# A twelve-stage transformer kernel: layer norm applied by the scalar engine, weight and input halves made by GpSimd

## The chip, the cores and the metric

One core of a Trainium2 chip runs the whole program in one launch. The metric is the device time of one execution in microseconds (us), taken as the median of several runs. Five engines have their own in-order instruction queues and meet through semaphores: TensorE (PE: matmuls and transposes), VectorE (DVE), ScalarE (ACT: activation functions, copies out of the matmul banks), GpSimd (POOL) and SyncE (SP, which here issues transfers).

## The reference

A residual stream `x` of 2,048 tokens by 128 features goes through four layers, each an ffn, an attention and the same ffn again. Twelve times a layer norm over the features is followed by a stage that adds to `x`:

```python
def _layernorm(x, axis=-1, eps=1e-05):
    m = jnp.mean(x, axis=axis, keepdims=True)
    v = jnp.var(x, axis=axis, keepdims=True)
    return (x - m) / jnp.sqrt(v + eps)
...
    x = x + 0.5 * _L0_ffn_ref(_layernorm(x, axis=-1), ...)    # top-2 mixture of 8 experts
    x = x + _L0_attn_ref(_layernorm(x, axis=-1), ...)         # softmax attention, 16 heads
    x = x + 0.5 * _L0_ffn_ref(_layernorm(x, axis=-1), ...)
    x = x + 0.5 * _L1_ffn_ref(_layernorm(x, axis=-1), ...)    # gated, ternary weights
    x = x + _L1_attn_ref(_layernorm(x, axis=-1), ...)         # pooled keys
    x = x + 0.5 * _L1_ffn_ref(_layernorm(x, axis=-1), ...)
    x = x + 0.5 * _L2_ffn_ref(_layernorm(x, axis=-1), ...)    # experts choose tokens
    ...                                                       # L2 attention (linear), L2 ffn
    x = x + 0.5 * _L3_ffn_ref(_layernorm(x, axis=-1), ...)    # top-1 mixture of experts
    ...                                                       # L3 attention, L3 ffn
```

The two things that the change touches inside a stage are the gated ffn of layer 1 and the pooled keys, which have a layer norm of their own on top of the common one:

```python
    def _L1_ffn_ref(x, w1_w, w1_s, w2_w, w2_s, h1_w, h1_s, h2_w, h2_s, w3_w, w3_s):
        h = jax.nn.silu(_tlin(x, w1_w, w1_s)) * _tlin(x, w2_w, w2_s)
        h = jax.nn.gelu(_tlin(h, h1_w, h1_s), approximate=False)
        h = jax.nn.gelu(_tlin(h, h2_w, h2_s), approximate=False)
        return _tlin(h, w3_w, w3_s)
...
        h = _layer_norm(hidden_states, gamma, beta)             # L1 attention
        keys = jnp.einsum('bsd,ed->bse', h, Wk) + bk
        values = jnp.einsum('bsd,ed->bse', h, Wv) + bv
        key_att = jnp.einsum('bsd,ed->bse', keys, Wka) + bka
        keys_weight = jnp.exp(key_att / jnp.sqrt(jnp.asarray(d_model, h.dtype)))
        keys_weight = keys_weight / jnp.cumsum(keys_weight, axis=1)
        pooled_keys = jnp.cumsum(keys_weight * keys, axis=1)
        return pooled_keys * values
```

## The kernel before

The stream stays on the chip as `x`, 128 partitions by 16 tiles by 128 features, in four chunks of four tiles. The stages are numbered n = 0 to 11; the boundary behind stage n is m = n + 1, and a barrier of all five queues stands there. Each stage is written as one program for each engine.

The norm of the next stage begins inside the stage before. When a chunk c of `x` has its last addition, each engine's program comes to `finish_*(c)`. DVE takes mean and variance (`stats_dve`, L195 and L199). GpSimd adds eps and takes the power -0.5 (`stats_pool`, L205 and L208). DVE then writes the normed tiles `xn` (`apply_dve`, L213: four instructions of 128x128 a chunk), but does so one chunk later, in `finish_dve(c + 1)` or, for the last, in `begin_dve`. PE turns `xn` with four transposes (`features_pe`, L185), two chunks later in `finish_pe(c + 2)` or in `begin_pe`; ACT copies the result to `xT` (`features_act`, L240). What follows a boundary on an engine waits at the barrier; what stands in `finish_*` goes in between the stage's own work, in the order in which the program is written.

Products of full precision are made of three matmuls on halves of the numbers: a rounded high half and the rest. In the gated ffn of layer 1 the weights `w1`, `w2` (128x512 each) and `h1`, `h2` (128x2048 each) are halved at the end of the stage before: ACT casts the high half (L864), DVE subtracts it for the low half (L870), both when the stage comes to chunk 3. The four weights come by transfers that SP issues late in the stage before. In the last kind of ffn (L3) ACT and GpSimd halve the whole normed input, 128x2048, at the stage's start (L1831, L1954).

The first and third stages (L0 ffn) end with a sum over experts for each chunk, 16 matmuls at L524, called combine(c) below, whose result DVE adds to `x` (L749, L750). The second stage (L0 attention) is a chain of 128 steps: scores (L2267 and L2297 on PE), row maxima (L2482, DVE), exponentials (L2412, ACT), values (L2312, PE); a chunk of `x` becomes ready after every quarter of the steps, so three of the four `finish_*` stand among the steps. The gated ffn runs its chunks through up, h1, h2 and down projections, interleaved over the chunks (up of c + 2 right behind down of c), with six matmul banks that are used in turn, and ACT reads each of them: L967 (Silu), L978 (Gelu) and L988 (the last Gelu). L1 attention gets `xT` through DVE (L1110), which multiplies by gamma and adds beta.

Of the kernel before, what the change touches and what calls it, by code (L numbers as in the profile page):

```python
# [97 lines left out]
def build(nc, ins, out):  # L98
    ctx = ExitStack()
    with ctx:  # L100
# [23 lines left out]
        rs = sb("rs", [128, NT])  # L124
# [50 lines left out]
        var2, rstd2, xn2_set = (signal(n) for n in ("var2", "rstd2", "xn2_set"))  # L175
# [16 lines left out]
        def stats_dve(q, m, c, src, done):  # L192
            e = q.e
            for t in range(4 * c, 4 * c + 4):
                a = e.bn_stats(st[:, t, :], src[:, t, :])  # L195
# [4 lines left out]
            a.then_inc(*done.tick(m, c))  # L200

        def stats_pool(q, m, c, ready, done):
            e, r = q.e, rs[:, 4 * c:4 * c + 4]
            q.wait_ge(*ready.at(m, c))
            e.tensor_scalar(r, mv[:, 4 * c:4 * c + 4, 1], EPS, None, ALU.add).then_inc(*steppool.tick())  # L205
            q.wait_ge(*steppool.now())
            q.wait_ge(*const_in.at())
            e.tensor_tensor(r, r, cF("mhalf")[:, 4 * c:4 * c + 4], ALU.pow).then_inc(*done.tick(m, c))  # L208

        def apply_dve(q, m, c, src, dst, ready, done):  # L210
            q.wait_ge(*ready.at(m, c))
            for t in range(4 * c, 4 * c + 4):
                a = q.e.tensor_scalar(dst[:, t, :], src[:, t, :], mv[:, t, 0:1], rs[:, t:t + 1], ALU.subtract, ALU.mult)  # L213
            a.then_inc(*done.tick(m, c))

        def norm_dve(q, m, c):
            apply_dve(q, m, c, x, XN[m % 2], rstd, xn_set)
            if m == 4:
                n = XN[m % 2]
                if c > 0:  # L220
                    apply_dve(q, m, c - 1, n, n, rstd2, xn2_set)
                q.wait_ge(*xn_set.at(m, c))
                stats_dve(q, m, c, n, var2)

        def norm_pool(q, m, c):
            if m == 4:
                stats_pool(q, m, c, var2, rstd2)
# [14 lines left out]
        def finish_pe(q, m, c, stage, pre):  # L242
            if m < LAST:
                if c == 3:
                    pre.pe(q)
                if m != 4 and c >= 2:
                    features_pe(q, m, c - 2, stage)

        def finish_act(q, m, c, stage, pre):
            if m < LAST:  # L250
                if c == 3:
                    pre.act(q)
                if m != 4 and c >= 2:
                    features_act(q, m, c - 2, stage)
                    pre.halve_act(q, c - 2)

        def finish_dve(q, m, c, pre, ready=None):
            if m < LAST:
                if c == 3:
                    pre.dve(q)  # L260
                if c > 0:
                    norm_dve(q, m, c - 1)
                q.wait_ge(*(ready or xsum.at(m, c)))
                stats_dve(q, m, c, x, var)

        def finish_pool(q, m, c, pre):
            if m < LAST:
                if c == 3:
                    pre.pool(q)
                if c > 0:  # L270
                    norm_pool(q, m, c - 1)
                stats_pool(q, m, c, var, rstd)
                if c >= 2:
                    pre.halve_pool(q, c - 2)
# [6 lines left out]
        def begin_pe(q, m, stage, pre):  # L281
# [6 lines left out]
            for c in range(CHUNKS):  # L288
                if c >= 2:
# [9 lines left out]
        def begin_act(q, m, stage, pre):  # L299
            if m == 4:  # L300
                return
            for c in (2, 3):
                features_act(q, m, c, stage)
            pre.halve_act(q, 2)
# [5 lines left out]
        def begin_dve(q, m):  # L310
            norm_dve(q, m, 3)

        def begin_pool(q, m, pre):
            norm_pool(q, m, 3)
            for c in (2, 3):
# [70 lines left out]
        def l0_ffn(n, pre, prepare):  # L386
# [366 lines left out]
            def pool(q):  # L753
# [25 lines left out]
                for i in range(8):  # L779
# [10 lines left out]
                    high(i, 5)  # L790
                for c in range(CHUNKS):
# [50 lines left out]
        def pre_l1(m):  # L842
# [18 lines left out]
            def act(q):  # L861
# [4 lines left out]
            def dve(q):  # L866
                q.wait_ge(*pre_in[m % 2].at(m))
                for s in raw:
# [2003 lines left out]
```

## Time and profile before

| | us |
|---|---|
| median of 3 runs | 1928.36 (1923.52 to 1930.6) |
| the profiled execution, own time | 1929.26 |
| its span in the trace | 1927.4 |
| PE busy | 1578.5 (82%) |
| DVE busy | 1292.7 (67%) |
| ACT busy | 1008.6 (52%) |
| POOL busy | 563.6 (29%) |
| mean granted TensorE clock | 0.887 of full |

The busy shares are means over twelve stages with different limits, so they don't say what one boundary or one stage waits for; the timeline of that place does. In a timeline row the bracket tells how long the engine had been idle before the instruction and what ended the wait. A row of a group gives busy time and mean duration of all its instructions, and then the idle time just before them.

### The profile page before, as it was taken

To read this page: it belongs to the slowest core of one execution; us is meant where nothing else is said; L and a number is where in the kernel's file an instruction comes from. 1 tells how busy PE (TensorE), PEld (TensorE's weight loads), DVE (VectorE), ACT (ScalarE), POOL (GpSimd) and SP (SyncE) were. 2 spreads that over 40 slices of the span, in tenths; PEclk is the share of its full clock that TensorE was granted. 3 is DMA by queue.
4 is the path that set the end of the run, shared out by engine and by line. 5 is a ranking of instruction groups with operands and counts; after the bars stand their busy time and mean duration, and the time that the engine had idled before them with its cause. 6 is when DMAs were issued, how large, how long until landed. Compare 5 with 4: busy or idle time off the path is not lost.

```text
span 1927.4 us, 25626 instructions
## 1 busy us (share of the span) xinstructions
PE 1578.5 (82%) x9076; PEld 1065.9 (55%) x9076; DVE 1292.7 (67%) x3055; ACT 1008.6 (52%) x1774; POOL 563.6 (29%) x543
## 2 busy tenths in 40 slices
PE   4998499999699699748998976996893799995694
PEld 3776133322477478526887964986892222223693
DVE  5688378884588734494434966596783688874583
ACT  2553177778454355225436722761671378883372
POOL 3674100001387200123016637663205100002303
PEclk9999589989799799868998987996996699997797
DMA  4210814400121200011000010001561723300473
GB/s 148 60 52 14 141 23 50 50 1 1 59 82 38 66 1 1 12 50 45 1 1 11 1 42 3 2 1 46 171 186 35 171 36 47 50 1 2 140 217 92
DMA packets 113702, 103.64 MB, mean 54 GB/s; under 512 B 17654, under 2 KB 98630, under 8 KB 113352
## 3 DMA queue, kind: packets, MB, share of 16 engines
q1 hardware_dynamic: 110734, 97.02, 21.0%
q0 software_dynamic: 2048, 4.20, 0.7%
q8 instruction: 72, 1.18, 0.3%
q10 hardware_dynamic: 792, 0.79, 0.2%
q14 instruction: 56, 0.46, 0.1%
HBM read 88.21 MB, written 13.76 MB: 53 GB/s over the span
## 4 chain that ended last, share of the span: by engine, by line
PE 49%; DVE 29%; POOL 8%; issue 5%; ACT 4%; DMA 3%; another core or an unknown queue 1%; POOLq 1%; SPq 0%; DVEq 0%; ACTq 0%
PE bank L93 9%; PE bank L95 8%; PE bank L94 8%; PE bank L2297 5%; PE bank L2312 5%; PE bank L2267 4%; DVE x L1471 4%; DVE mx L2482 4%; DVE xn L213 3%; PE bank L2274 2%; DVE st L195 2%; DVE q L687 1%; POOL yg L1963 1%; PE bank L185 1%; DMA qq<-scratch 1%
## 5 line engine op out<-in xcount | busy, mean ns | idle before, releaser
L2482 DVE TENSOR_REDUCE mx<-bank 128x1 f32<-128x512 f32 (+1 forms) x512 | 323.6, 680 | 79.4 <-PE bank L2267 76.7
L2412 ACT ACTIVATE e<-bank 128x512 f32<-128x512 f32 x512 | 276.7, 596 | 63.9 <-PE bank L2297 60.8
L2297 PE MATMUL bank<-qq,kk 99*128 99x512 bf16 (+1 forms) x512 | 162.7, 398 | 2.3 <-ACT e L2412 1.8
L1487 POOL TENSOR_TENSOR midl<-mid,midh 128x512 fp32r<-128x512 f32 (+1 forms) x96 | 126.2, 1320 | 81.7 <-ACT midh L1407 81.6
L2549 POOL TENSOR_TENSOR osb<-ot,rc 128x128 f32<-128x128 f32 x32 | 13.0, 407 | 455.8 <-DVE rc L2507 455.8
L1011 DVE TENSOR_TENSOR hl<-q,hh 128x512 fp32r<-128x512 f32 x64 | 47.0, 734 | 126.1 <-ACT hh L981 104.1
L185 PE MATMUL bank<-cf,xn 128*128 128x128 f32 x192 | 43.4, 368 | 106.1 <-DVE xn L213 93.8
L205 POOL TENSOR_SCALAR rs<-mv 128x4 f32<-128x4 f32 x52 | 13.1, 253 | 392.1 <-DVE mv L199 392.0
L93 PE MATMUL bank<-wdh,midh 128*128 128x256 f32 (+1 forms) x384 | 111.6, 291 | 11.4 <-DVE x L1471 11.2
L240 ACT COPY xT<-bank 128x512 f32<-128x512 f32 x44 | 25.8, 586 | 179.4 <-PE bank L185 179.2
L2267 PE MATMUL bank<-qq,kk 72*128 72x512 bf16 x256 | 89.2, 424 | 25.2 <-DMA qq<-scratch 22.9
L95 PE MATMUL bank<-wdh,midl 128*128 128x256 f32 (+1 forms) x384 | 109.1, 284 | 0.0
L94 PE MATMUL bank<-wdl,midh 128*128 128x256 f32 (+1 forms) x384 | 108.9, 284 | 0.0
L2396 ACT CAST qq<-bank 3x512 bf16<-3x512 f32 (+1 forms) x128 | 74.0, 578 | 66.4 <-PE bank L2274 63.2
L95 PE MATMUL bank<-hh,h_l 128*128 128x512 f32 x256 | 100.3, 392 | 0.0
L1402 ACT ACTIVATE mid<-bank,bu 128x512 f32<-128x512 f32 (+1 forms) x96 | 65.9, 687 | 64.2 <-PE bank L95 57.0
L2297 PEld LDWEIGHTS bank<-qq,kk 99*128 99x128 bf16 (+1 forms) x512 | 32.4, 98 | 120.3 <-issue 59.8
L2267 PE MATMUL bank<-kk,qq 72*128 72x512 bf16 x256 | 86.7, 418 | 10.4 <-DMA kk<-scratch 10.4
L185 PEld LDWEIGHTS bank<-cf,xn 128*128 128x128 f32 x192 | 29.4, 188 | 115.5 <-issue 54.8
L588 ACT ACTIVATE q<-bank 128x512 f32<-128x512 f32 x96 | 57.3, 597 | 65.7 <-PE bank L95 64.0
L1963 POOL DMA_INDIRECT yg<-sorted_y,slot x32 | 31.0, 968 | 197.6 <-DMA sorted_y<-y 188.7
L1471 DVE SCALAR_TENSOR_TENSOR x<-ysb,gate,x 128x128 f32<-128x128 f32 x176 | 87.3, 570 | 0.1
(393 smaller groups left out, 4614.4 us busy)
## 6 DMA issues: line engine op xcount, KB each, us to landing
w<-in_L_ffn_W SPq DMA_DIRECT2D x30, 512.0 KB
w<-in_L_ffn_W SPq DMA_DIRECT2D x30, 256.0 KB
qq<-scratch SPq DMA_DIRECT2D x19, 384.0 KB
w<-in_L_ffn_w_kernel SPq DMA_DIRECT2D x16, 344.0 KB
w<-in_L_ffn_w_kernel SPq DMA_DIRECT2D x16, 320.0 KB
wo<-in_L_ffn_wo_kernel SPq DMA_DIRECT2D x16, 320.0 KB
w<-in_L_ffn_W SPq DMA_DIRECT2D x30, 128.0 KB
sorted_y<-y SPq DMA_DIRECT2D x30, 128.0 KB, 1.8
```

What stands on the lines that cost most here:

```text
L93: e.matmul(o, l[0], r[0], start=start, stop=False)
L94: e.matmul(o, l[0], r[1], start=False, stop=False)
L95: return e.matmul(o, l[1], r[0], start=False, stop=stop)
L185: return e.transpose(o, i, ident[0:p, 0:p] if i.dtype == F32 else identb[0:p, 0:p])
L1471: e.scalar_tensor_tensor(x[:, t, :], y[:, h * 128:h * 128 + 128], gate[:, t, 2 * g + h:2 * g + h + 1], x[:, t, :], ALU.mult, ALU.add).then ...
L1487: e.tensor_tensor(l[0:fn, o], mid[i % 2][0:fn, o], h[0:fn, o].bitcast(F32), ALU.subtract).then_inc(*l2_m_lo.tick(n, i, f))
L2267: e.matmul(p, l[:, qt * 128:(qt + 1) * 128], r, start=True, stop=True).then_inc(*at_a.tick(n, t, u, j))
L2297: e.matmul(b_bank(t, u, j), keys(kk[0:K], t, b)[:, k * 128:(k + 1) * 128], queries(qq[0:K], t, b), start=True, stop=True).then_inc(*at_b.t ...
L2312: a = e.matmul(bank[6][32 * b:32 * b + (32 if kind == 0 else 9), :], lv, er[half * 4 + b][:, j * 512:(j + 1) * 512], start=(k == 0), stop= ...
L2396: e.copy(queries(pieces[(t // 4) % 2][0][96:K], t, b), i_).then_inc(*at_mrow.tick(n, t, b))
L2412: e.activation(er[u][:, j * 512:(j + 1) * 512], b_bank(t, u, j), ACT.Exp, bias=0.0, scale=scale).then_inc(*at_e.tick(n, t, u, j))
L2482: e.tensor_reduce(mxa[t % 3][:, o:o + nkb], bank[place_a["a", t, u, j]].rearrange("p (k n) -> p k n", k=nkb), X, ALU.max).then_inc(*at_max ...
```

## The change

- The normed tiles are written by ACT (`apply_act`, `Identity` with a column for scale and one for bias) instead of DVE. The scale is `rs`; the bias is `nb` = -mean times `rs`: DVE makes -mean, GpSimd multiplies, one 128x4 instruction each for every chunk. `apply_act(c)` stands in `finish_act(c)` itself, no chunk later.
- Transposes and copies to `xT` move from two chunks later to one (`lag`), except at the boundary behind the second stage.
- The second norm of the pooled keys is not taken over the tiles any more: GpSimd works it into `rs` (five more 128x4 instructions a chunk at m = 4). ACT instead of DVE applies gamma and beta (`turn_act`).
- The halves of the gated ffn's weights are all made by GpSimd (`early`): behind the third stage ahead of that boundary's `finish_pool`, in L1 attention at chunks 1 and 3.
- The L3 ffn's input is halved chunk by chunk at the boundary ahead of it.

```diff
-        def norm_dve(q, m, c):
-            apply_dve(q, m, c, x, XN[m % 2], rstd, xn_set)
-            if m == 4:
...
+        def apply_act(q, m, c):
+            q.wait_ge(*rstd.at(m, c))
             for t in range(4 * c, 4 * c + 4):
-                a = q.e.tensor_scalar(dst[:, t, :], src[:, t, :], mv[:, t, 0:1], rs[:, t:t + 1], ALU.subtract, ALU.mult)
...
+                a = q.e.activation(XN[m % 2][:, t, :], x[:, t, :], ACT.Identity, bias=nb[:, t:t + 1], scale=rs[:, t:t + 1])
+            a.then_inc(*xn_set.tick(m, c))
+
+        def lag(m):
+
+            return 2 if m == 2 else 1
...
+            chain(e.tensor_scalar(rs[:, k], mv[:, k, 1], EPS, None, ALU.add))
+            chain(e.tensor_tensor(rs[:, k], rs[:, k], cF("mhalf")[:, k], ALU.pow))
+            if m == 4:
+                chain(e.tensor_tensor(sq[:, k], mv[:, k, 1], rs[:, k], ALU.mult))
+                chain(e.tensor_tensor(sq[:, k], sq[:, k], rs[:, k], ALU.mult))
+                chain(e.tensor_scalar(sq[:, k], sq[:, k], EPS, None, ALU.add))
+                chain(e.tensor_tensor(sq[:, k], sq[:, k], cF("mhalf")[:, k], ALU.pow))
+                chain(e.tensor_tensor(rs[:, k], rs[:, k], sq[:, k], ALU.mult))
+            q.wait_ge(*step.at("mean", m, c))
+            e.tensor_tensor(nb[:, k], nb[:, k], rs[:, k], ALU.mult).then_inc(*rstd.tick(m, c))
...
-                if m != 4 and c >= 2:
-                    features_act(q, m, c - 2, stage)
-                    pre.halve_act(q, c - 2)
+                if m != 4 and c >= lag(m):
+                    features_act(q, m, c - lag(m), stage)
+                apply_act(q, m, c)
+                if m != 4 and c >= lag(m):
+                    pre.halve_act(q, c - lag(m))
...
+                for k in range(4):
+                    nxt.early(q, k)
                 for c in range(CHUNKS):
                     finish_pool(q, m, c, nxt)
...
+            def early(q, k):
+                s = ("w1", "w2", "h1", "h2")[k]
                 q.wait_ge(*pre_in[m % 2].at(m))
-                for s in raw:
-                    q.e.copy(W[s][0], raw[s]).then_inc(*w_hi.tick(m, s))
...
+                q.e.tensor_copy(W[s][0], raw[s]).then_inc(*w_lo.tick(m, s, "high"))
+                q.wait_ge(*w_lo.now())
+                q.e.tensor_tensor(W[s][1], raw[s], W[s][0].bitcast(F32), ALU.subtract).then_inc(*w_lo.tick(m, s))
...
+                    for k in ((0, 1) if c == 1 else (2, 3) if c == 3 else ()):
+                        nxt.early(q, k)
                     if c > 0:
                         finish_pool(q, m, c - 1, nxt)
```

GpSimd's queue at the end of the third stage: `hid` are the last expert's halves, `rs` the norm's factor, one pair of its rows for each chunk (the first chunk's is shown). Before:

```order
L774 CAST hid_176<-q_172 128x512
L774 CAST hid_177<-q_173 128x512
L774 CAST hid_178<-q_174 48x512
L205 TENSOR_SCALAR rs<-mv 128x4
L208 TENSOR_TENSOR rs<-rs,cf 128x4
```

And now (`w1h`, `h1h` and so on are the high halves of the next stage's weights, `w_l` and `h_l` the low ones):

```order
L776 CAST hid_178<-q_174 48x512
L868 CAST w1h_224<-w_164_216 128x512
L870 TENSOR_TENSOR w_l_217<-w_164_216,w1h_224 128x512
L868 CAST w2h_225<-w_166_218 128x512
L870 TENSOR_TENSOR w_l_219<-w_166_218,w2h_225 128x512
L868 CAST h1h_226<-h_168_220 128x2048
L870 TENSOR_TENSOR h_l_221<-h_168_220,h1h_226 128x2048
L868 CAST h2h_227<-h_170_222 128x2048
L870 TENSOR_TENSOR h_l_223<-h_170_222,h2h_227 128x2048
L214 TENSOR_SCALAR rs<-mv 128x4
L215 TENSOR_TENSOR rs<-rs,cf 128x4
L223 TENSOR_TENSOR nb<-nb,rs 128x4
```

Eight instructions stand ahead of the first chunk's factor, and each chunk has a third small one.

PE's queue at the same place: the last expert sums (`d`), then combine(2) (`xT0r`) and combine(3) (`xn0r`), between them transposes of `xn`. Before:

```order
L524 MATMUL bank<-xd_208,d_207 128x256
L524 MATMUL bank<-xd_208,xT0r 128x256 x16
L185 MATMUL bank<-cf,xn 128x128 x4
L524 MATMUL bank<-xd_208,xn0r 128x256 x16
L185 MATMUL bank<-cf,xn 128x128 x12
```

And now:

```order
L526 MATMUL bank<-xd_208,d_207 128x256
L184 MATMUL bank<-cf,xn 128x128 x4
L526 MATMUL bank<-xd_208,xT0r 128x256 x16
L184 MATMUL bank<-cf,xn 128x128 x4
L526 MATMUL bank<-xd_208,xn0r 128x256 x16
L184 MATMUL bank<-cf,xn 128x128 x8
```

The first chunk's transposes have moved ahead of combine(2), the second's ahead of combine(3). The first stage ends in the same way.

ACT's queue in the gated ffn (fourth stage), where the first chunk has gone down: `hh` is a high half, `q` an activation. Before:

```order
L978 ACTIVATE q_238<-bank,sc_214 128x512
L981 CAST hh_232<-q_238 128x512
L967 ACT_TABLE_LOAD
L967 ACTIVATE q_239<-bank,sc_214 128x512
L970 CAST hh_234<-q_239 128x512
```

And now:

```order
L978 ACTIVATE q_238<-bank,sc_214 128x512
L981 CAST hh_232<-q_238 128x512
L228 ACTIVATE xn<-x,nb,rs 128x128 x4
L967 ACT_TABLE_LOAD
L967 ACTIVATE q_239<-bank,sc_214 128x512
L970 CAST hh_234<-q_239 128x512
```

The apply of the chunk just finished stands ahead of the table load and of all Silu evictions of the chunk two further on. In the second stage it stands in the same way among the exponentials.

## Rows read from the trace of the kernel before

**Rows 1.** The page's chain of work that ended last: by engine, by line.

```profile
PE 49%; DVE 29%; POOL 8%; issue 5%; ACT 4%; DMA 3%; another core or an unknown queue 1%; POOLq 1%; SPq 0%; DVEq 0%; ACTq 0%
PE bank L93 9%; PE bank L95 8%; PE bank L94 8%; PE bank L2297 5%; PE bank L2312 5%; PE bank L2267 4%; DVE x L1471 4%; DVE mx L2482 4%; DVE xn L213 3%; PE bank L2274 2%; DVE st L195 2%; DVE q L687 1%; POOL yg L1963 1%; PE bank L185 1%; DMA q
```

**Rows 2.** Groups by shape, norm: operation xcount | busy us, mean ns | idle before, releaser.

```profile
L213 DVE TENSOR_SCALAR xn<-x,mv,rs 128x128 f32<-128x128 f32 x192 | 65.5, 403 | 29.9 <-POOL rs L208 29.9
...
L208 POOL TENSOR_TENSOR rs<-rs,cf 128x4 f32<-128x4 f32 x52 | 54.3, 1044 | 4.3
...
L185 PE MATMUL bank<-cf,xn 128*128 128x128 f32 x192 | 43.4, 368 | 106.1 <-DVE xn L213 93.8 <-POOLq L319 11.0 <-DVE x L1037 0.7
...
L205 POOL TENSOR_SCALAR rs<-mv 128x4 f32<-128x4 f32 x52 | 13.1, 253 | 392.1 <-DVE mv L199 392.0
```

**Rows 3.** Timeline, third stage's end: start us, us, engine line op [idle before <-releaser].

```profile
645.84 0.87 DVE L195 BATCH_NORM_STATS2 st<-x 128x6 f32<-128x128 f32 x4
...
648.61 1.11 DVE L213 TENSOR_SCALAR xn<-x,mv,rs 128x128 f32<-128x128 f32 x4 [0.19 <-POOL rs L208]
...
650.25 3.00 PE L524 MATMUL bank<-xd,xn0r 128*128 128x256 f32 x16
...
652.87 0.62 ACT L864 CAST w1h<-w 128x512 fp32r<-128x512 f32 x1 [1.76 <-DMA s<-in_L_ffn_w_s]
653.40 0.61 ACT L864 CAST w2h<-w 128x512 fp32r<-128x512 f32 x1
...
657.12 2.28 DVE L870 TENSOR_TENSOR h_l<-h,h1h 128x2048 fp32r<-128x2048 f32 x1
...
666.56 1.09 PE L185 MATMUL bank<-cf,xn 128*128 128x128 f32 x4 [2.70 <-DVE xn L213]
...
668.38 0.62 ACT L949 CAST xxh<-xT 128x512 fp32r<-128x512 f32 x1
```

**Rows 4.** Groups by shape, GpSimd (POOL): two subtractions of halves.

```profile
L1296 POOL TENSOR_TENSOR xT1r<-xT,xn1r 128x512 fp32r<-128x512 f32 x8 | 10.2, 1269 | 8.4 <-ACT xn1r L1292 8.4
...
L1954 POOL TENSOR_TENSOR xhl<-xn,xhh 128x2048 fp32r<-128x2048 f32 x2 | 9.0, 4496 | 15.1 <-ACT xhh L1831 15.1
```

**Rows 5.** Instructions of two lines, POOL casts: duration ns min/median/max.

```profile
L2561 POOL CAST e<-e x3: 611/611/616, 200.0 to 203.2; 128x512 bf16<-128x512 f32 x3
...
L1281 POOL CAST wuh<-wu x2: 1321/1552/1784, 884.7 to 1160.2; 128x1364 fp32r<-128x1364 f32 x2
```

**Rows 6.** Groups by shape, ScalarE (ACT): activations with a column operand.

```profile
L1857 ACT ACTIVATE h<-bank,bc 128x256 f32<-128x256 f32 x60 | 28.4, 475 | 42.8 <-PE bank L95 42.8
...
L988 ACT ACTIVATE g<-bank,sc 128x512 f32<-128x512 f32 x32 | 21.2, 688 | 33.2 <-PE bank L95 33.1
```

**Rows 7.** Three windows: length; busy PE, PEld, DVE, ACT, POOL; clock, DMA share, GB/s.

```profile
230.00:480.00 250.00, 237.10 (x1554) 76.42 (x1556) 193.61 (x390) 186.20 (x341) 14.80 (x25) 0.92 0.22 28
668.40:812.00 143.60, 131.45 (x618) 107.30 (x618) 59.02 (x166) 67.08 (x96) 10.04 (x15) 0.96 0.01 2
816.00:872.00 56.00, 23.54 (x62) 12.02 (x62) 51.19 (x83) 12.79 (x17) 11.62 (x11) 0.62 0.17 53
```

**Rows 8.** Timeline, fourth stage, after its first down projection.

```profile
722.79 1.28 ACT L967 ACT_TABLE_LOAD   x1 [2.91 <-PE bank L95]
...
723.65 0.38 DVE L199 BATCH_NORM_AGGREGATE mv<-st 128x2 f32<-128x6 f32 x4
...
724.09 0.69 ACT L967 ACTIVATE q<-bank,sc 128x512 f32<-128x512 f32 x1
```

**Rows 9.** Timeline, second stage, a chunk's end within the steps.

```profile
325.86 0.38 DVE L199 BATCH_NORM_AGGREGATE mv<-st 128x2 f32<-128x6 f32 x4
...
326.29 0.60 PE L2297 MATMUL bank<-qq,kk 99*128 99x512 bf16 x2
```

**Rows 10.** Timeline, end of the first stage.

```profile
177.73 3.78 PE L524 MATMUL bank<-xd,xT0r 128*128 128x256 f32 x16 [1.02 <-DVE x L750]
...
190.99 1.90 SPq L2104 DMA_DIRECT2D scratch<-e  x3
```

More of the change, by code:

```diff
@@ L123, in build @@
         mv = sb("mv", [128, NT, 2])
-        rs = sb("rs", [128, NT])
+        rs, nb, sq = (sb(k, [128, NT]) for k in ("rs", "nb", "sq"))
         lg_sb = sb("lg", [128, 128])
@@ L225, in norm_pool, with stats_pool, chain @@
-        def norm_pool(q, m, c):
-            if m == 4:
-                stats_pool(q, m, c, var2, rstd2)
+            a.then_inc(*var.tick(m, c))
+            q.wait_ge(*var.now())
+            e.tensor_scalar(nb[:, k], mv[:, k, 0], -1.0, None, ALU.mult).then_inc(*step.tick("mean", m, c))
+        def stats_pool(q, m, c):
+            e, k = q.e, slice(4 * c, 4 * c + 4)
+            def chain(a):
+                a.then_inc(*steppool.tick())
+                q.wait_ge(*steppool.now())
+            q.wait_ge(*const_in.at())
+            q.wait_ge(*var.at(m, c))
+            chain(e.tensor_scalar(rs[:, k], mv[:, k, 1], EPS, None, ALU.add))
[8 more added lines that the diff above has]
+            e.tensor_tensor(nb[:, k], nb[:, k], rs[:, k], ALU.mult).then_inc(*rstd.tick(m, c))
@@ L245, in finish_pe @@
                     pre.pe(q)
-                if m != 4 and c >= 2:
-                    features_pe(q, m, c - 2, stage)
+                if m != 4 and c >= lag(m):
+                    features_pe(q, m, c - lag(m), stage)
         def finish_act(q, m, c, stage, pre):
             if m < LAST:
-                if c == 3:
+                if c == 3 and m != 4:
                     pre.act(q)
-                if m != 4 and c >= 2:
-                    features_act(q, m, c - 2, stage)
-                    pre.halve_act(q, c - 2)
+                if m != 4 and c >= lag(m):
+                    features_act(q, m, c - lag(m), stage)
+                apply_act(q, m, c)
+                if m != 4 and c >= lag(m):
+                    pre.halve_act(q, c - lag(m))
         def finish_dve(q, m, c, pre, ready=None):
@@ L300, in begin_act @@
             if m == 4:
+                pre.act(q)
                 return
-            for c in (2, 3):
+            for c in range(4 - lag(m), CHUNKS):
                 features_act(q, m, c, stage)
-            pre.halve_act(q, 2)
+                if c < 3:
+                    pre.halve_act(q, c)
             if pre.route is not None:
@@ L308, in begin_act @@
             pre.halve_act(q, 3)
-        def begin_dve(q, m):
-            norm_dve(q, m, 3)
         def begin_pool(q, m, pre):
-            norm_pool(q, m, 3)
-            for c in (2, 3):
+            for c in range(4 - lag(m), CHUNKS):
                 pre.halve_pool(q, c)
@@ L1106, in turn_pe, with turn_act @@
                 a.then_inc(*w4_turn.tick(c))
[L1108 removed]
+            def turn_act(q, c):
+                q.wait_ge(*pre_in[m % 2].at(m))
                 q.wait_ge(*w4_turn.at(c))
[L1110 to L1111 removed]
+                q.e.activation(xT[:, c * 512:(c + 1) * 512], bank[place["x", c]], ACT.Identity, bias=cols[:, 1:2],
+                               scale=cols[:, 0:1]).then_inc(*w4_xt.tick("x", c))
             def project_pe(q, c):
@@ L1720, in sp, with halve_act, halve_pool @@
                 q.e.dma_start(wrb, ins["L3_ffn_br"].partition_broadcast(128)).then_inc(*pre_in[m % 2].land(m))
-            return Pre(sp, wrb, route=wr)
+            def halve_act(q, c):
+                q.wait_ge(*xn_set.at(m, c))
+                q.e.copy(cut(hi, c), cut(xn, c)).then_inc(*x_hi.tick(m, "in", c))
+            def halve_pool(q, c):
+                q.wait_ge(*x_hi.at(m, "in", c))
+                q.e.tensor_tensor(cut(lo, c), cut(xn, c), cut(hi, c).bitcast(F32), ALU.subtract).then_inc(*x_lo.tick(m, "in", c))
+            return Pre(sp, (wrb, (hi, lo)), route=wr, halve_act=halve_act, halve_pool=halve_pool)
         def l3_ffn(n, pre, prepare):
@@ L1828, in act @@
                 e = q.e
-                for c in range(CHUNKS):
-                    q.wait_ge(*xn_set.at(n, c))
-                e.copy(xh[0], xn[:, :, :].rearrange("p t n -> p (t n)")).then_inc(*x_hi.tick(n))
                 def fetch(i):
```

77 lines of the change are left out of this document (21 added, 56 removed).

## The prediction

> **What bounds the kernel now.** First I read the chain of work that ended last. PE has 49% of it, DVE 29%, GpSimd 8%, ACT only 4%; the apply on DVE (L213) has 3% of the span, about 55 of its 65.5 busy us, and PE waited mostly for `xn` before its transposes [rows 1, 2]. So the norm does lie on the path, and the engine that is to take it over looks free on the average. Then I read the boundaries in time. At the end of the third stage the path is: last addition, statistics (0.87 us for four), factor, apply (1.11), transposes (1.09 at the lower clock), copy, barrier [rows 3]. DVE does all but the transposes and the copy, and the weight halves too. Last I read windows of the stages in which the norm stands between the stage's own instructions. In the attention PE is busy 237.1 of 250 us and ACT 186.2; in the gated ffn PE is busy 131.5 of 143.6 and ACT 67.1; in the pooled keys DVE 51.2 of 56 [rows 7]. In the first two PE sets the pace and nothing that holds it up is won back; in the third DVE does.
>
> **The apply itself.** No row shows four 128x128 activations with two columns. Two rows give the slope: 475 ns for 256 columns, 688 for 512 [rows 6], so 0.83 ns a column and about 368 ns for 128. Copies that follow each other start 0.53 us apart at 0.62 us long [rows 3], an overlap of 0.09; four take 4 x 0.28 + 0.09 = 1.2 us, as an estimate, and at most 1.5 without overlap. Before it was 1.11. The Trainium skill ("ScalarE: Activation LUTs", What ACT_TABLE_LOAD costs) gives 186 ns + 0.833 ns a column, about 93 ns more for each column operand and 93 ns of overlap; by that four take about 1.6 us, an estimate, and the 48 applies some 20 us more than by my value if none were hidden. The rows with one and with two columns agree with its slope.
>
> **The factor.** GpSimd now has a third instruction of 128x4 a chunk. A bare one takes 253 ns, the power 1044 [rows 2]; the new multiply lies between, and I take 0.4 with its semaphore, since it has no power in it. From the end of the statistics to `nb` that makes 1.9 us, before 1.5. At m = 4 there are eight, two of them powers: 2 x 1.1 + 6 x 0.35 = 4.3 us.
>
> **Third boundary: +21 (18 to 25).** The halves need the transfers, and these land at 652.9, where ACT's first cast starts [rows 3]. From there GpSimd runs the eight instructions that now stand ahead of its first factor. Its subtractions take 1.27 us for 512 columns and 4.50 for 2048 [rows 4]; its casts 0.61 for 512 and 1.32 for 1364 [rows 5], so about 2.0 for 2048. Sum: 2 x (0.61 + 1.27) + 2 x (2.0 + 4.5) = 16.8, and GpSimd is free at 669.7, when the next stage had already begun (668.4). Then in a row: factor 1.8, apply 1.2, transposes 1.1, which now stand ahead of combine(2), combine(2) 3.0 to 3.8 [rows 3, 10], transposes of the second chunk 1.1, combine(3) 3.0, its last addition 0.7, statistics 1.3, factor 1.9, apply 1.2, transposes 1.1, copy and barrier 1.3. That ends at about 689.5 against 668.4. The subtractions that DVE loses (two of 2.28 us among them) lay on the old path and are counted in the 668.4. If the transfers landed early, 17 of the 21 would vanish; their last one waits for its queue, whose order has not changed.
>
> **First boundary: +5 (2 to 8).** The same order of PE without the weights. combine(2) started at 177.73, as soon as its banks were free [rows 10]. Now it stands behind the first chunk's transposes, which need statistics 1.3, factor 1.9, apply 1.2 and 1.1: some 5 us later, and the store of the next stage's keys (190.99, SP), for which that stage's first matmuls wait through scratch, slides as much.
>
> **Gated ffn: +12 and +7.5 (6 to 17, 3 to 10).** After the first down projection the statistics end at 724.03. ACT had no use of them: it loaded the Silu table at 722.79 and went on at 724.09 [rows 8]. Now the apply stands ahead of the load: 724.03 + 4.3 + 1.2 + 1.28 for the table = 730.8, so ACT goes on 6.7 us late. Behind it are all evictions of the next up projection; PE has six banks and little slack, so all but about 0.5 us reach it. The second chunk does the same, the third stands where only the last down is left, and the fourth is the boundary's: 6.4 + 5.9 = 12.3. The second gated ffn has the short factor chain: 3.9 + 3.5 = 7.4.
>
> **Attention: +9 (6 to 12).** Statistics of a chunk end at 326.24 and PE's scores go on at 326.29 [rows 9]. The apply holds ACT until 326.24 + 1.9 + 1.2 = 329.3, where it would have begun the next exponentials at about 326.3. Three buffers of exponentials cover little of it, since a step is 2 us (250 us for 128). Three chunks of this kind at 3 us.
>
> **The pooled keys and their two boundaries: -5.5 (-11 to +2).** DVE loses four gamma evictions, the applies and the weights' subtractions (the two long ones alone 4.6 us [rows 3]), in a stage in which it is the bound; ahead of it the second norm's statistics, 1.3. In return GpSimd's two long halves, 13 us, stand ahead of the third chunk's factor and end at about the time of the last statistics. I take 4 us there and 1.5 ahead, nearer to the smaller end, since DVE's scans and GpSimd's halves then run side by side.
>
> **The rest: +3 (0 to 8).** Each other boundary has 0.4 us more of factor and 0.1 more of apply, and less DVE work ahead of the last chunk. The L3 halving (4.50 us on GpSimd [rows 4], after a cast on ACT) is hidden by the routing, which its readers need too; if that cover were gone its removal would win 4 to 6 us twice. Its last piece, a cast of 0.6 and a subtraction of 1.27, now stands ahead of two barriers. That makes 9 x 0.5 + 2 x 1.9 = 8 at most, and nothing if DVE's shorter queue gives it back; I take 3.
>
> **Sum.** 21 + 5 + 12.3 + 7.4 + 9 - 5.5 + 3 = +52. The profiled execution took 1929.3 us (span 1927.4), 1 us over the median of 1928.4, so I forecast 1981 for the median.
>
> **Rivals.** (1) The waits of ACT inside the stages are absorbed. For it: ACT has 64 us of slack in the attention's 250, six banks in the ffn. Against: PE has only 13. Then 12.3 + 7.4 + 9 fall to 1 or 2: 1981 - 27 = 1954. (2) Faster: the norm leaves the path. If DVE is what bounds each boundary, the 55 us of L213 go, and only the last chunk of twelve boundaries pays an apply, 12 x 1.2 = 14. The third boundary's 21 stay: 1928 - 55 + 14 + 21 = 1908. It decides where ACT reaches the apply after the factor is there; the gated ffn's ACT, which waited for PE at 722.79, speaks against it. The Trainium skill ("SBUF — State Buffer", Who interferes with whom) says that DVE and GpSimd share a port pair and ACT has its own, which speaks for this rival; L213's mean of 403 ns against 278 for a quarter of an undisturbed four fits [rows 2, 3]. (3) Gains of DVE in the pooled keys and the L2 stages are larger than I put them and cancel half the ffn's loss and all of the attention's: within 0.5%, about 1930. That needs 50 us of gains, nearly as long as the whole pooled-key stage, 56 [rows 7]. (4) The small multiplies on GpSimd cost as much as the power, 1.04 us. Then each of the two ffn chunks loses four times 0.65 more, and some 20 chunks on the path elsewhere 0.65: 5 + 13 = +18, 1999. The row nearest in size speaks against it, the power's own row for it.
>
> **How the numbers follow.** Forecast 0.62; all its lower bounds together give 1952, all its upper ones 2010, and its own range is two thirds of the way, 1962 to 2000; rival 1 0.19; rival 2 0.06; rival 3 0.06; rival 4 0.07. The predicted time is 1981. The range of 1946 to 2004 leaves out rivals 2 and 3 and the far tails. A change under 0.5%, about 10 us, can't be told here: faster 0.06, same 0.06, slower 0.88.
>
> **What would show it.** At the third boundary: GpSimd's cast of `w1h` near 653, the first factor near 670, combine(2) behind transposes near 674, the next stage near 689. In the gated ffn: ACT idle before the apply with GpSimd as releaser, 4 to 5 us, and PE idle behind ACT twice per stage. In the attention: three idle times of ACT of 2 us each and as many of PE. In the pooled keys a shorter stage. Wrong would make it: applies that find their factor ready, or a third boundary under 10 us longer, which would mean that the halves ran while something else was late anyway.

## The result and the profile after

| | before | after |
|---|---|---|
| median of 10 runs each, us | 1927.49 (1923.26 to 1940.55) | 2016.92 (2011.39 to 2020.11) |
| the profiled execution, us | 1929.26 | 2013.46 |
| its span, us | 1927.4 | 2011.7 |
| granted TensorE clock | 0.887 | 0.874 |

The ratio is 1.0457, with an interval of 1.0436 to 1.0478: slower, as forecast, but above the range that was given (1946 to 2004), and above the 2010 that all its upper bounds make together. The profiled span grew by 84 us where the sum said 52.

The page of after, its chain of work that ended last, by engine:

```profile
PE 47%; DVE 23%; POOL 11%; ACT 8%; issue 6%; DMA 3%; POOLq 1%; SPq 1%; another core or an unknown queue 0%; ACTq 0%; DVEq 0%
```

DVE went from 29% to 23%, ACT and GpSimd took 4 and 3 points each [rows 1]: the work did leave DVE's part of the path, and came back as more in theirs. The groups by shape of after (operation, count, busy us and mean ns, idle before and its releaser) answer to [rows 2]:

```profile
L228 ACT ACTIVATE xn<-x,nb,rs 128x128 f32<-128x128 f32 x192 | 79.0, 482 | 206.2 <-POOL nb L223 206.2
L215 POOL TENSOR_TENSOR rs<-rs,cf 128x4 f32<-128x4 f32 x48 | 51.4, 1070 | 4.0
L184 PE MATMUL bank<-cf,xn 128*128 128x128 f32 x192 | 43.7, 370 | 151.8 <-ACT xn L228 146.9 <-POOLq L321 3.5 <-DVE x L1037 0.7
...
L223 POOL TENSOR_TENSOR nb<-nb,rs 128x4 f32<-128x4 f32 x48 | 10.3, 215 | 3.8
```

The apply alone is 13.5 us longer in all. The last columns matter more: DVE used to be idle 29.9 us before its applies, ACT is idle 206.2 before the same ones, and PE's idle time before the transposes rose from 106.1 to 151.8.

Where it went is read from the barriers, which divide both traces alike (length of a stage from the last engine's arrival at one barrier to that at the next, worked out from the two traces, in us):

| stage | before | after | | stage | before | after |
|---|---|---|---|---|---|---|
| start | 29.0 | +2.2 | | second gated ffn | 145.8 | +8.0 |
| L0 ffn | 167.4 | +3.5 | | L2 ffn | 128.8 | +9.1 |
| L0 attention | 301.6 | +11.3 | | L2 attention | 53.8 | +4.3 |
| L0 ffn (third) | 169.7 | +18.1 | | L2 ffn | 129.9 | +8.3 |
| gated ffn | 147.0 | +14.8 | | L3 ffn | 154.2 | -0.2 |
| pooled keys | 57.1 | +3.6 | | L3 attention, L3 ffn | 443.3 | +1.3 |

**Third stage.** The timeline of after at its end answers to [rows 3]:

```profile
667.92 0.61 POOL L868 CAST w1h<-w 128x512 fp32r<-128x512 f32 x1 [15.36 <-DMA s<-in_L_ffn_w_s]
...
680.09 4.49 POOL L870 TENSOR_TENSOR h_l<-h,h2h 128x2048 fp32r<-128x2048 f32 x1
...
684.55 0.23 POOL L214 TENSOR_SCALAR rs<-mv 128x4 f32<-128x4 f32 x1
...
686.22 1.65 ACT L228 ACTIVATE xn<-x,nb,rs 128x128 f32<-128x128 f32 x4 [26.18 <-POOL nb L223]
...
688.01 1.09 PE L184 MATMUL bank<-cf,xn 128*128 128x128 f32 x4 [26.57 <-ACT xn L228]
...
688.75 3.16 PE L526 MATMUL bank<-xd,xT0r 128*128 128x256 f32 x16
```

From the landing of the weights to GpSimd's first factor are 684.55 - 667.92 = 16.63 us, all of them halves. ACT was idle for 26 us, PE for 27, and combine(2) (L526 here) stands behind that.

**Gated ffn and attention.** Two timelines of after; the first answers to [rows 8], the second to [rows 9]:

```profile
762.76 1.65 ACT L228 ACTIVATE xn<-x,nb,rs 128x128 f32<-128x128 f32 x4 [8.24 <-POOL nb L223]
...
764.43 1.28 ACT L967 ACT_TABLE_LOAD   x1
765.72 0.69 ACT L967 ACTIVATE q<-bank,sc 128x512 f32<-128x512 f32 x1
...
766.46 0.80 PE L93 MATMUL bank<-xxh,w1h 128*128 128x512 f32 x1 [5.70 <-ACT q L967]
```

```profile
331.76 1.65 ACT L228 ACTIVATE xn<-x,nb,rs 128x128 f32<-128x128 f32 x4 [2.98 <-POOL nb L223]
...
334.08 0.61 PE L2301 MATMUL bank<-qq,kk 99*128 99x512 bf16 x1 [3.63 <-ACT e L2416]
```

The second column is how long ACT's four instructions take; the bracket is what ACT lost to the factor. Right behind, PE is idle because ACT, not itself late with its own work, had been standing: 5.70 us in the gated ffn, 3.63 in the attention.

### The profile page after: what moved, and what is told of

Read it like the earlier page. It is cut to its first block, busy times and chain, and to the rows that moved or that the text cites. A ratio compares the mean times of both kernels' runs of the same rounds, so it can differ in the third digit from the quotient of the medians.

```text
span 2011.7 us, 25743 instructions
## 1 busy us (share of the span) xinstructions
PE 1589.8 (79%) x9076; PEld 1075.1 (53%) x9076; DVE 1223.0 (61%) x2851; ACT 1077.5 (54%) x1968; POOL 616.6 (31%) x625
## 3 DMA queue, kind: packets, MB, share of 16 engines
q1 hardware_dynamic: 110734, 97.02, 19.8%
## 4 chain that ended last, share of the span: by engine, by line
PE 47%; DVE 23%; POOL 11%; ACT 8%; issue 6%; DMA 3%; POOLq 1%; SPq 1%; another core or an unknown queue 0%; ACTq 0%; DVEq 0%
PE bank L93 9%; PE bank L94 8%; PE bank L95 8%; PE bank L2301 5%; PE bank L2316 5%; PE bank L2271 4%; DVE x L1470 4%; DVE mx L2486 4%; ACT xn L228 3%; PE bank L2278 2%; POOL rs L215 2%; DVE q L689 1%; POOL yg L1967 1%; DVE hl L1933 1%; PE bank L184 1%
## 5 line engine op out<-in xcount | busy, mean ns | idle before, releaser
L228 ACT ACTIVATE xn<-x,nb,rs 128x128 f32<-128x128 f32 x192 | 79.0, 482 | 206.2 <-POOL nb L223 206.2
L2301 PE MATMUL bank<-qq,kk 99*128 99x512 bf16 (+1 forms) x512 | 163.7, 399 | 12.3 <-ACT e L2416 11.9
L184 PE MATMUL bank<-cf,xn 128*128 128x128 f32 x192 | 43.7, 370 | 151.8 <-ACT xn L228 146.9
L1486 POOL TENSOR_TENSOR midl<-mid,midh 128x512 fp32r<-128x512 f32 (+1 forms) x96 | 131.4, 1378 | 66.1 <-ACT midh L1406 65.9
L214 POOL TENSOR_SCALAR rs<-mv 128x4 f32<-128x4 f32 x48 | 11.3, 236 | 361.1 <-DVE mv L198 361.0
L184 PEld LDWEIGHTS bank<-cf,xn 128*128 128x128 f32 x192 | 29.9, 190 | 161.6 <-issue 96.1
```

Source lines behind the costliest of these rows:

```text
L184: return e.transpose(o, i, ident[0:p, 0:p] if i.dtype == F32 else identb[0:p, 0:p])
L228: a = q.e.activation(XN[m % 2][:, t, :], x[:, t, :], ACT.Identity, bias=nb[:, t:t + 1], scale=rs[:, t:t + 1])
L1486: e.tensor_tensor(l[0:fn, o], mid[i % 2][0:fn, o], h[0:fn, o].bitcast(F32), ALU.subtract).then_inc(*l2_m_lo.tick(n, i, f))
L2301: e.matmul(b_bank(t, u, j), keys(kk[0:K], t, b)[:, k * 128:(k + 1) * 128], queries(qq[0:K], t, b), start=True, stop=True).then_inc(*at_b.t ...
```

## The experiments

All kernels are edits of the changed one. "Span" is that of a kernel's profiled execution; stages are compared with before, from one profiled execution each. Experiments 1 to 4, 5 to 8, and 9 and 10 ran on three chips, where before took 1925.65, 1931.75 and 1931.63 us, so medians of different chips are compared by their ratios to before.

**1. Transposes and copies two chunks later again.**

```diff
-            return 2 if m == 2 else 1
+            return 2
```

> Only the places of the transposes and their copies go back to two chunks later; the apply stays on ACT where the change put it. Order theory (the time went into work that stands behind a wait in an in-order queue): PE's last down products in the two L2 ffn stages no longer stand behind transposes that wait for ACT, 8 us each back, 3 us each in the first and third stage; together 18 to 25 us less than the changed kernel, about 1995 us. Engine theory (the apply on ACT and the halves on GpSimd are simply longer there): the same work on the same engines, so 2012 to 2020.

Measured 1999.52 us, ratio 1.0398 (1.0374 to 1.0421). The ratio falls by some 11 us, between the two theories; the span falls by 18.1, the lower end of what was expected, but not where it was expected. L0 ffn gives back all of its loss (now -0.3) and the first L2 ffn half (+4.2); the third (+15.3), the gated ffn (+14.7) and the second L2 ffn (+7.6) give back little or nothing, and the second gated ffn loses 3.8 more (+11.9). The attention's boundary had a lag of 2 already; its +13.1 instead of +11.3 shows how far a stage can differ without an edit of its lag. The lag is a small part.

**2. The apply one chunk later too**, where DVE had done it, on ACT.

```diff
-                apply_act(q, m, c)
+                if c > 0:
+                    apply_act(q, m, c - 1)
...
         def begin_act(q, m):
+            apply_act(q, m, 3)
```

with edit 1.

> As the first, and ACT applies a chunk one chunk later, as DVE did before, the last one behind the stage's own work. Order theory: ACT finds the factor ready, so the attention gives back 9 to 11 us, the two gated ffn 12 and 7, on top of the 18 to 25: about 1970 us. Engine theory: every apply still takes ACT's time, and nothing but a few us comes back: above 2005.

Measured 1947.79 us, ratio 1.0118 (1.0085 to 1.0151): some 65 of the 88 us by which after was slower are gone, with the engine unchanged; about 47 were expected. The attention is now 4.6 us shorter than before, the gated ffn 1.3, and the timeline shows why. ACT in this kernel, in the attention and in the gated ffn:

```profile
379.21 1.65 ACT L228 ACTIVATE xn<-x,nb,rs 128x128 f32<-128x128 f32 x4
...
760.40 1.65 ACT L228 ACTIVATE xn<-x,nb,rs 128x128 f32<-128x128 f32 x4
...
763.40 1.28 ACT L969 ACT_TABLE_LOAD   x1 [1.36 <-PE bank L95]
```

No bracket stands behind these applies: the factor is there when ACT comes to them. The waits of ACT for the factor, all in all, of after and of this kernel (us in total, times, longest):

```profile
ACT xn L228 <- POOL nb L223: 206.2, 37, 26.2
```

```profile
ACT xn L228 <- POOL nb L223: 94.6, 20, 28.2
```

The longest is still there, at the third boundary (stage +18.0): no lag moves that one, since GpSimd itself is late.

**3. The gated weights' halves on ACT and DVE again.**

```diff
-                for k in range(4):
-                    nxt.early(q, k)
...
-            def early(q, k):
+            def act(q):
+                for s in raw:
+                    q.e.copy(W[s][0], raw[s]).then_inc(*w_hi.tick(m, s))
...
+            def dve(q):
+                for s in raw:
+                    q.e.tensor_tensor(W[s][1], raw[s], W[s][0].bitcast(F32), ALU.subtract).then_inc(*w_set.tick(m, s))
```

and the same in L1 attention; the rest as changed.

> The weight halves of the gated ffn go back to ACT (casts) and DVE (subtractions), the rest of the change stays. Order theory: the third stage loses the 17 us for which GpSimd's factors waited, less what DVE's subtractions cost at its end, about 12 to 15 us; in the pooled keys DVE no longer runs beside GpSimd's long halves, where its products took 4.6 and 4.8 us instead of 0.7, 8 to 10 us: 1992 to 1997. Engine theory: only the difference of the engines' times comes back, 33.6 on GpSimd against 22 on the other two, about 11 us: 2006.

Measured 2002.55 us, ratio 1.0406 (1.0389 to 1.0423). The third stage falls from +18.1 to +6.1, as the order theory said, the pooled keys only from +3.6 to +1.0. In sum that is 12 us of span (10 by the ratio), which is what the engine theory said, and half of what I expected.

**4. The same halves by GpSimd, but behind the third stage's barrier.**

```diff
-                for k in range(4):
-                    nxt.early(q, k)
...
+                if n == 3:
+                    for k in range(4):
+                        pre.early(q, k)
```

> GpSimd still makes all halves, but those of the first gated ffn at the start of that stage instead of ahead of the third boundary's factors. Order theory: the third stage ends 15 to 17 us sooner, the fourth waits 2 to 5 us for the halves: 2002 to 2006. Engine theory: the same instructions on the same engine: 2014 to 2020.

Measured 2008.61 us, ratio 1.0439 (1.0421 to 1.0456): a gain of 10 in the span, under the 11 to 15 that were expected, and of some 3.5 by the ratio, whose interval overlaps that of after. The third stage falls by 19.8 (to -1.7), but the gated ffn rises by 9.5 (to +24.3). Its first product waits for a half, where after had a wait of 2.3; and beside GpSimd's long subtractions, which run until 702.6, a subtraction on DVE that takes 0.69 us otherwise takes 3.58, and PE waits for that one. In the timeline of this kernel:

```profile
685.25 1.26 POOL L868 TENSOR_TENSOR w_l<-w,w1h 128x512 fp32r<-128x512 f32 x1
...
688.97 0.77 PE L93 MATMUL bank<-xxh,w1h 128*128 128x512 f32 x1 [5.14 <-POOL w_l L868]
...
699.59 3.58 DVE L1009 TENSOR_TENSOR hl<-q,hh 128x512 fp32r<-128x512 f32 x1 [0.68 <-ACT hh L968]
...
703.23 0.79 PE L93 MATMUL bank<-hh,h1h 128*128 128x512 f32 x1 [3.96 <-DVE hl L1009]
```

I had taken only the first of these waits into account. Where GpSimd makes the halves behind the barrier, they still cost at least half of what they cost ahead of it.

**5. Edits 2 and 3 together.** What is left of the change: the apply on ACT, the folded norm, the L3 input's halves.

> Apply on ACT one chunk later and the gated ffn's weight halves on ACT and DVE as before. Order theory: of the 20 us that the late apply still has over the kernel before, 18 stand in the third stage, ahead of whose factors GpSimd makes the halves; 13 to 16 of them go, and 1 to 3 in the pooled keys: 1928 to 1934, with the two L2 ffn stages still 5 to 7 us longer each. Engine theory: 11 us, 1937.

Measured 1925.9 us, ratio 0.9966 (0.9949 to 0.9982) against before at 1931.75 on the same chip: a little faster than before, under the bound of 0.5%, and faster than the 1928 to 1934 that I expected. Of 84 us of span 93 are gone. The two parts do not add up: alone they give 65.6 and 12.3, together 93.4, since edit 3 is worth more once the applies have moved: 18.3 us instead of 12.0 at the third stage (now -0.3), 5.2 instead of 2.6 in the pooled keys, 3.2 instead of nothing in the L2 attention, which has no such halves (not explained). The pooled keys are 6.8 us shorter than before.

**6. As 5, with the L2 ffn's first applies ahead of its last casts.**

```diff
+                    elif s == "end" and i in (11, 12):
+                        apply_act(q, m, i - 11)
```

> As the one before, and in the two L2 ffn stages ACT applies the first two chunks ahead of its last activations, where their factors have been ready, instead of behind them. Order theory: PE's transposes find the tiles, its last down products follow at once and at the higher clock, 5 to 7 us each: 1916 to 1922, below the kernel before. Engine theory: the same eight activations on the same engine, no change against the one before.

Measured 1923.74 us, ratio 0.994 (0.9914 to 0.9965). The two L2 ffn stages fall by 3.7 and 3.1 against experiment 5, less than expected, and the median by 2, which the runs do not tell from nothing: the L3 ffn behind them was 8 us longer in the profiled execution, where ACT waited for a queue that the profile does not name, and PE, behind it and DVE, up to 13 us. The second L2 ffn stays 3.9 above before.

**7. As 2, but the apply on DVE**, in the place where DVE had it.

```diff
-                a = q.e.activation(XN[m % 2][:, t, :], x[:, t, :], ACT.Identity, bias=nb[:, t:t + 1], scale=rs[:, t:t + 1])
+                a = q.e.tensor_scalar(XN[m % 2][:, t, :], x[:, t, :], rs[:, t:t + 1], nb[:, t:t + 1], ALU.mult, ALU.add)
```

> As the late apply on ACT, but DVE executes it, at the places of the kernel before; GpSimd's halves stay as in the change. Order theory: the engine matters little once the place is right; 10 us or so in the L2 ffn stages come back because DVE's place there is better, the third stage keeps its 17 to 18: 1935 to 1945. Engine theory: 48 chunks at 1.65 on ACT against 1.11 on DVE, 26 us, and more: below 1922.

Measured 1953.14 us, ratio 1.0111 (1.0081 to 1.014): the same as experiment 2 within the intervals, and slower than both theories said. Its group:

```profile
L228 DVE TENSOR_SCALAR xn<-x,rs,nb 128x128 f32<-128x128 f32 x192 | 74.9, 452 | 52.8 <-POOL nb L223 52.8
```

On DVE the applies are busy for 74.9 us in all, on ACT for 79.0: the 26 us of the engine theory were not there to be won. The equal sum hides opposite parts: with DVE the gated ffn is 7.6 us shorter and the two L2 ffn 5.0 and 3.3 (now +0.3 and +3.5), the pooled keys are 4.0 longer, the start 3.2 and the L3 attention 3.0.

**8. As 2, with each activation cut into two of 64 columns.**

```diff
-                a = q.e.activation(XN[m % 2][:, t, :], x[:, t, :], ACT.Identity, bias=nb[:, t:t + 1], scale=rs[:, t:t + 1])
+                for h in (slice(0, 64), slice(64, 128)):
+                    a = q.e.activation(XN[m % 2][:, t, h], x[:, t, h], ACT.Identity, bias=nb[:, t:t + 1], scale=rs[:, t:t + 1])
```

> As the late apply on ACT, with each activation of 128 columns made as two of 64, which makes ACT's work for a chunk about 1.1 us longer (2.7 instead of 1.65), 53 us over the program. Order theory: only the last chunks, one at each boundary, are on the path: 10 to 18 us more than the late apply, 1958 to 1966. Engine theory: 40 to 53 us more, 1988 to 2001.

Measured 1978.32 us, ratio 1.0239 (1.0204 to 1.0275). Its group:

```profile
L229 ACT ACTIVATE xn<-x,nb,rs 128x64 f32<-128x64 f32 x384 | 132.2, 428 | 85.2 <-POOL nb L223 85.2
```

The added busy time is 132.2 - 79.0 = 53 us; the span grew by 31 (23 by the ratios), more than the order theory said and less than the engine theory. So about half of an apply's duration is on the path, not just that of each boundary's last chunk: the start, the first stage and the two attentions of L0 and L3 each pay 4 to 7 us, the second L2 ffn 3. My guess is that where chunks finish in quick succession all four count; no run separates that.

**9. As 5, with DVE for the boundaries 4, 7 and 9 alone.**

```diff
+        by_dve = (4, 7, 9)
...
+                if c > 0 and m not in by_dve:
+                    apply_act(q, m, c - 1)
...
+                if c > 0 and m in by_dve:
+                    apply_dve(q, m, c - 1)
```

> The late apply, weight halves on ACT and DVE, and the engine of the apply chosen by place: DVE behind the first gated ffn and the two L2 ffn stages, ACT everywhere else. If the stages add up as the two late runs show them one by one (on DVE the fourth stage is 8 us and the two L2 ffn stages are 4 and 3 us shorter than on ACT), it is 12 to 16 us below the late apply with old halves, 1908 to 1914 on a chip whose kernel before takes 1928, a ratio of about 0.99. If the differences were chance of single runs, it stays at 0.9966.

Measured 1915.93 us, ratio 0.9908 (0.9877 to 0.9939), the lowest of all, though the interval overlaps that of experiment 6. By the ratios that is 11 us below experiment 5, a little under the 12 to 16 that were expected. The two profiled executions do not show it (spans 1918.2 and 1918.3), since the one here has the longer L3 ffn of experiment 6, by 8 us. Boundary 4 shows when the engine does matter. Its last chunk's factor is the long one of eight instructions, and the apply of that chunk stands in `begin_act` ahead of the eviction of the first chunk's transposes. Experiment 5 there, and then this one:

```profile
796.82 1.65 ACT L228 ACTIVATE xn<-x,nb,rs 128x128 f32<-128x128 f32 x4 [7.67 <-POOL nb L223]
798.37 0.76 ACT L1115 ACTIVATE xT<-bank,cols 128x512 f32<-128x512 f32 x1
799.27 2.05 PE L1123 MATMUL bank<-xT,wk 128*128 128x512 f32 x2 [7.07 <-ACT xT L1115]
```

```profile
793.76 0.78 ACT L1127 ACTIVATE xT<-bank,cols 128x512 f32<-128x512 f32 x1 [4.68 <-PE bank L187]
...
799.25 1.11 DVE L237 TENSOR_SCALAR xn<-x,rs,nb 128x128 f32<-128x128 f32 x4 [3.82 <-POOL nb L226]
```

With the wait on DVE, ACT evicts the first chunk ahead of the last factor instead of behind it. The gated ffn is 6.7 us shorter than in experiment 5, the two L2 ffn 2.5 and 2.2.

**10. Edits 3 and 7 together**: the apply on DVE with all else as in 5.

> As the late apply on ACT with old halves, but DVE executes every apply: what is left of the change is the folded second norm, the factor's third instruction, the gamma eviction on ACT and the L3 halving. Order theory: the engine matters by a few us only, ratio 0.995 to 1.000. Engine theory: 26 us below the same on ACT, ratio 0.983.

Measured 1930.97 us, ratio 0.9999 (0.9981 to 1.0017): no difference from before. Against experiment 5 (0.9966, interval up to 0.9982) the engine as such is worth some 0.3%.

## Why the prediction was wrong in size and right in sign

**The mechanism held.** The theory was that work is lost where an in-order queue waits for something that is not there yet; its rival, that ACT is the wrong engine for the apply. Experiment 2 is the main test: with the engine unchanged and the places moved back, some 65 us are gone. Experiments 7 and 10 reject the rival: in the old order ACT and DVE give the same time (1.0118 and 1.0111), and with the halves taken back too ACT is slightly the better one. Experiment 9 bears the theory out as well. That nothing but the order counts is not shown: experiments 1, 3 and 8 came out between the two theories or at the engine theory's sum, and in 8 about half of the added duration was paid.

**The terms worked out from rows were nearly right.** Third boundary +21 (measured +18.1; GpSimd's chain 16.8, measured 16.63), first +5 (+3.5), gated ffn +12.3 and +7.4 (+14.8 and +8.0), attention +9 (+11.3): 54.7 forecast, 55.7 measured. That the sums agree within 1 us is in part luck, since the errors (-2.9, -1.5, +2.5, +0.6, +2.3) cancel. At the third boundary 2 of the missing 3 us are the landing of the weights, 152.9 us after the stage's start and not 154.9 as in before; the steps that the prediction lists from 669.7 on add up to 688.4 to 689.2, not 689.5, and the factor there is GpSimd's, not DVE's. Rival 1 (the waits are absorbed) falls: ACT's idle time became PE's. The waits of PE for the exponentials in the attention's stretch, before and then after, say it:

```profile
PE bank L2297 <- ACT e L2412: 1.0, 3, 0.5
```

```profile
PE bank L2301 <- ACT e L2416: 11.0, 6, 3.6
```

So do PE's waits for ACT and DVE in the gated ffn's stretch, before and then after:

```profile
PE bank L1118 <- DVE xT L1110: 2.0, 2, 1.0
...
PE bank L93 <- ACT q L967: 0.3, 1, 0.3
```

```profile
PE bank L93 <- ACT q L967: 11.3, 2, 5.7
PE bank L1119 <- ACT xT L1111: 8.0, 2, 7.1
```

The two waits for the Silu evictions (L967) make 11.3 us where 12.3 were forecast. The other row is the boundary behind the stage, m = 4, where PE waits up to 7.1 us for ACT's gamma eviction, behind the long factor (experiment 9). The barriers count that in the gated ffn's +14.8; the prediction had a gain of 1.5 there.

**The step that failed is "The rest: +3 (0 to 8)".** It measured +25 (start 2.2, L2 ffn 9.1 and 8.3, L2 attention 4.3, the L3 stages 1.1 in all). I had given each of these boundaries 0.5 us of longer factor and apply, and asked only about the last chunk. I never walked through the L2 ffn's end as I did the others. The start and the L2 attention come back with the places (experiment 2: -1.1 and +0.2); the two L2 ffn do not (+5.3 and +6.8). The timelines of after there, first of ACT, then of PE, and the factor on GpSimd:

```profile
1192.39 0.62 ACT L1406 CAST midh<-mid 85x512 fp32r<-85x512 f32 x1
1192.91 1.65 ACT L228 ACTIVATE xn<-x,nb,rs 128x128 f32<-128x128 f32 x4
```

```profile
1183.28 0.58 PE L93 MATMUL bank<-wdh,midh 128*128 128x256 f32 x1 [5.05 <-DVE x L1470]
...
1194.70 0.63 PE L184 MATMUL bank<-cf,xn 128*128 128x128 f32 x4 [2.06 <-ACT xn L228]
1197.55 1.12 PE L184 MATMUL bank<-cf,xn 128*128 128x128 f32 x4 [2.22 <-ACT xn L228]
...
1198.68 0.41 PE L94 MATMUL bank<-wdl,midh 128*128 128x256 f32 x1
```

```profile
1162.35 0.35 POOL L223 TENSOR_TENSOR nb<-nb,rs 128x4 f32<-128x4 f32 x1
```

The first chunk's factor had been ready for 30 us, but its apply stands on ACT behind all of the stage's casts. Ahead of the last down products PE now comes to the transposes of the first two chunks, where before had those of the first chunk alone, whose tiles were there, and it is idle twice. Behind the idle times the next 20 products or so run at the lower clock. Windows of after (length; busy PE, PEld, DVE, ACT, POOL; granted clock, DMA share, GB/s) ahead of the idle times and behind them, and then one of before behind the same transposes:

```profile
1189.60:1192.60 3.00, 3.00 (x22) 2.59 (x20) 0.00 (x0) 2.20 (x4) 1.37 (x2) 1.00 0.00 0
1198.70:1203.00 4.30, 4.30 (x22) 4.30 (x22) 0.45 (x2) 2.13 (x5) 0.00 (x0) 0.50 0.00 0
```

```profile
1130.00:1136.00 6.00, 6.00 (x53) 6.00 (x52) 3.53 (x13) 0.59 (x1) 2.53 (x3) 1.00 0.00 0
```

That is a granted 2.4 GHz, and then 1.2 GHz after 4.3 us of idling in two pieces: 0.41 us for a matmul of 256 columns instead of 0.28. These matmuls start 0.21 us apart instead of 0.12, which for 20 of them makes some 2 us, as an estimate. In before PE went through the same products without an idle time, at a granted 1.00 (from 1126 to 1136). Experiment 1 gives back 4.8 of the 9.1 in the first of the two stages and 0.8 of 8.3 in the second, experiment 6 all but 1.0 and 3.9, and with the apply in DVE's queue, where those casts do not stand, 0.3 and 3.5 are left (experiment 7). What the second keeps stays open. That the low clock costs part of it is read from these rows; no run takes it apart from the idle times.

**The second miss is "The pooled keys and their two boundaries: -5.5".** Of that, 4 were for the stage itself, which measured +3.6. The folded norm and the fewer instructions of DVE can do what they were to do: with late applies and without GpSimd's halves the stage is 6.8 us shorter (experiment 5). Late applies alone bring it from +3.6 to -1.7 (experiment 2), so the early applies, which I had not priced in this stage, are one half of the miss. The other is the step that "DVE's scans and GpSimd's halves then run side by side". They do not. DVE and GpSimd of after in that stage, and then DVE's same three instructions in experiment 5:

```profile
902.54 4.50 POOL L870 TENSOR_TENSOR h_l<-h,h1h 128x2048 fp32r<-128x2048 f32 x1
902.94 4.64 DVE L1207 TENSOR_TENSOR kk<-kk,cum 128x512 f32<-128x512 f32 x1
...
907.61 2.79 DVE L1209 TENSOR_TENSOR_SCAN cum<-cf,kk 128x512 f32<-128x512 f32 x1
...
909.41 5.29 POOL L870 TENSOR_TENSOR h_l<-h,h2h 128x2048 fp32r<-128x2048 f32 x1
...
910.44 4.80 DVE L1211 TENSOR_TENSOR pr<-cum,vals 128x512 f32<-128x512 f32 x1
```

```profile
839.76 0.69 DVE L1211 TENSOR_TENSOR kk<-kk,cum 128x512 f32<-128x512 f32 x1
...
840.49 1.22 DVE L1213 TENSOR_TENSOR_SCAN cum<-cf,kk 128x512 f32<-128x512 f32 x1
...
841.74 0.69 DVE L1215 TENSOR_TENSOR pr<-cum,vals 128x512 f32<-128x512 f32 x1
```

Each of the two products ends half a us behind the subtraction on GpSimd beside it: 4.64 and 4.80 us instead of 0.69, with the scan (2.79 instead of 1.22) 9.6 us in all, in the stage in which DVE sets the pace. The gain without the halves is smaller (2.6 and 5.2 us, experiments 3 and 5), since DVE then makes the subtractions itself. The Trainium skill ("SBUF — State Buffer", Who interferes with whom) has the rule, an exclusive lock on the port pair that DVE and GpSimd share. The prediction named it beside rival 2, as a reason why the change might be faster; the rows show that it spoke against this part of it, which moved casts from the engine with its own port to the one that shares.

**A small one is the apply.** I took 1.2 us for four; they take 1.65 in each undisturbed group above, 482 ns for one on the mean. The Trainium skill ("ScalarE: Activation LUTs", What ACT_TABLE_LOAD costs) gave about 1.6, an estimate, by its cost of each column operand, and this trace agrees with that rather than with my reading of rows that had one column each (the prediction says one and two). A power-like price for GpSimd's small multiplies (rival 4) falls: 215 ns on the mean against 1070 for the power. Rival 2 and rival 3 fall with the time.

Two signs named ahead of the run came true (GpSimd as ACT's releaser, combine(2) behind the transposes), one did not (a shorter pooled-key stage), and the third boundary is off by 3 of 21.

## What to carry to other kernels

When work moves to another engine, look first at what stands behind its wait in that engine's queue, and only then at what it costs there: here the places were worth some 65 us and the engine, in the same places, 1 to 6. Put an instruction that waits for a late factor as far down the queue as its reader lets you, and on the engine that has nothing else to do at that point. Walk through the end of every stage that the change touches, and not only through those that look exposed: the five terms worked out step by step were within 3 us each, and the two that were estimated in a lump held 31 of the 32 us that were missed. And before two engines are put side by side, look for rows in which they ran so.

## What the runs showed of the hardware that was not expected

- A long two-operand instruction on GpSimd holds up a short one on DVE for nearly its own whole length: 0.69 us became 4.64 and 4.80 beside subtractions of 4.50 and 5.29 us, and a scan went from 1.22 to 2.79. In experiment 4 another product on DVE, 0.69 us otherwise, took 3.58 beside the same halves.
- An activation of 64 columns with two column operands takes 428 ns on the mean, one of 128 columns 482: halving the width costs almost twice the time for the same elements (53 us for 192 of them).
- PE's granted clock fell from 1.00 to 0.50 after two idle times of 2.06 and 2.22 us with 0.63 us of transposes between them. A single idle time of 5.05 us, ahead of 1183.28 in the same stage, was followed by 0.50 as well:

```profile
1183.20:1189.40 6.20, 6.12 (x23) 5.66 (x24) 4.62 (x22) 1.30 (x2) 0.99 (x1) 0.50 0.00 0
```
